# A graph kernel on eight cores: row scalings of the tail moved from VectorE to ScalarE, loads in one queue in another order, sums on GpSimd later, new orders on four engines

## The diff under test

- Loads: the adjacency of group 0 comes in two halves at the head of SyncE's queue, then the first weights, W2 and Wa, x of group 0, the adjacency of group 1 and the rest. ScalarE issues only the diagonals. The mask of group 0 is made in two halves, each behind its own load, and `bias_columns` comes later in VectorE's order.
- The first spread uses all 128 rows (`sel` and `DROW` are padded with zeros); one warm-up matmul and the `idles` call are left out.
- GpSimd forms A + I and x + bias only after VectorE's last list split; the guard's sum is taken by the accumulator of ScalarE's exp, and the verdict's matmul has 28 columns in place of 128 and stands ahead of `tail_out(3)`.
- For tails 0 and 1 (graphs 0 to 5), ScalarE forms U and the output; VectorE forms the small factors `scales` and `shifts`.
- The last store is issued by ScalarE, and the outputs lie in DRAM tail by tail, with the rows of a tail contiguous.
- TensorE, ScalarE and VectorE have new orders throughout, and the banks new owners.

```diff
-WARM = 6
+WARM = 5
...
 TAILS = len(TAIL_GRAPHS)
+STORES = [0, 1, 3, 2]
...
-FIRST_SUM = [(1, 0), (0, 1), (5, 0), (0, 1)]
-LAST_SUM = [(3, 1), (4, 0), (0, 1), (5, 1)]
+FIRST_SUM = [(0, 0), (0, 1), (0, 1), (0, 1)]
+UNFIT = FLAGS * GRAPHS + TAILS
+LAST_SUM = [(3, 0), (4, 0), (5, 0), (5, 1)]
...
+SCALED = (0, 1)
 TAIL_DVE = ["stats1", "moments1", "U", "stats2", "moments2", "norm2"]
 TAIL_ACT = ["log", "root1", "rstd1", "root2", "rstd2"]
+SCALED_DVE = ["stats1", "moments1", "scales", "stats2", "moments2", "shifts"]
+SCALED_ACT = ["log", "root1", "rstd1", "U", "root2", "rstd2", "norm2"]
...
-        sel = sb("sel", [OWN, SLOTS, HALVES, NG])
+        sel = sb("sel", [P, SLOTS, HALVES, NG])
...
-        DROW = sb("diag_rows_sb", [OWN, P])
+        DROW = sb("diag_rows_sb", [P, P])
...
-        unfit, steepest_, flagged_ = sb("unfit", [P, P]), sb("steepest", [P, P]), sb("flagged", [P, FLAGS * GRAPHS])
+        unfit, steepest_ = sb("unfit", [P, UNFIT]), sb("steepest", [P, TAILS])
...
+        def done(t, name):
+
+            on_act = name in (SCALED_ACT if t in SCALED else TAIL_ACT)
+            steps = (SCALED_ACT if on_act else SCALED_DVE) if t in SCALED else (TAIL_ACT if on_act else TAIL_DVE)
+            return (act_tail if on_act else dve_tail)[t], at(steps, 0, name)
...
+        def stored(t):
+
+            mine = out[TAIL_GRAPHS[t][0] * P:(TAIL_GRAPHS[t][-1] + 1) * P, :]
+            return mine.rearrange("(p n) c -> p (n c)", n=len(TAIL_GRAPHS[t]))
+
+        def store(eng, t):
+            eng.wait_ge(*done(t, "norm2"))
+            eng.dma_start(stored(t), of(OUT, t)).then_inc(s_out, 16)
+
+        def adjacency(eng, h):
+            if h == 0:
+                eng.wait_ge(s_A[0], 16)
+                eng.wait_ge(s_A[1], 16)
+            else:
+                eng.wait_ge(s_A[2], 16)
...
-            eng.dma_start(A[0][:, :, :], adjT[:, 0:W]).then_inc(s_A[0], 16)
+            for pair in (0, 1):
+                eng.dma_start(A[0][:, 2 * pair:2 * pair + 2, :], adjT[pair * P:(pair + 1) * P, :]).then_inc(s_A[pair], 16)
+            eng.dma_start(CF[:, :], first).then_inc(s_first, 16)
+            eng.dma_start(CW[:, 0:2 * P], w2a).then_inc(s_w2, 16)
+            eng.dma_start(XT[0][:, :, :], xT[0:P, :]).then_inc(s_XT[0], 16)
+            eng.dma_start(A[1][:, :, :].rearrange("p (b a) c -> p b (a c)", b=2),
+                          adjT[2 * P:4 * P, :].rearrange("(b p) c -> p b c", b=2)).then_inc(s_A[2], 16)
             eng.dma_start(B2R[:, :], b2).then_inc(s_b2, 16)
-            eng.dma_start(XT[0][:, :, :], xT[:, 0:W]).then_inc(s_XT[0], 16)
-            eng.dma_start(A[1][:, :, :], adjT[:, W:2 * W]).then_inc(s_A[1], 16)
-            eng.dma_start(XT[1][:, :, :], xT[:, W:2 * W]).then_inc(s_XT[1], 16)
+            eng.dma_start(XT[1][:, :, :], xT[P:2 * P, :]).then_inc(s_XT[1], 16)
             eng.dma_start(WD2T, wd2T).then_inc(s_wd2, 16)
-            eng.dma_start(CW[:, 2 * P:5 * P], weights[:, 2 * P:5 * P]).then_inc(s_w3, 16)
+            eng.dma_start(CW[:, 2 * P:5 * P], weights).then_inc(s_w3, 16)
             eng.dma_start(BGR[:, :], bg).then_inc(s_bg, 16)
-            for t in range(TAILS):
...
-                eng.wait_ge(dve_tail[t], at(TAIL_DVE, 0, "norm2"))
-                eng.dma_start(out[:, bass.ds(TAIL_GRAPHS[t][0] * P, len(TAIL_GRAPHS[t]) * P)], of(OUT, t)).then_inc(s_out, 16)
+            for t in STORES[:-2]:
+                store(eng, t)
+
+            eng.wait_ge(s_verdict, 1)
+            flagged = eng.value_load(verdict[0:1, 0:1])
+            store(eng, STORES[-2])
...
-                eng.wait_ge(dve_tail[t], at(TAIL_DVE, 0, "U"))
+                eng.wait_ge(*done(t, "U"))
...
-                eng.wait_ge(s_judged, 3)
-                eng.matmul(bank("bad")[0:1, 0:P], onesw[:, 0:1], unfit[:, :], start=True, stop=True).then_inc(fills("bad"), 1)
+                eng.wait_ge(s_judged, 2)
+                eng.matmul(bank("bad")[0:1, 0:UNFIT], onesw[:, 0:1], unfit[:, :], start=True, stop=True).then_inc(fills("bad"), 1)
...
             spread(0)
-            idles("deg0", 1)
             degrees(0)
             lin1(0)
-            project(0)
             degrees(1)
             project(1)
+            bd_product()
             turn("direct", 0)
+            centred()
             starts(0)
+            project(0)
+            spread(1)
             lin2(0, 0)
-            spread(1)
             lin2(0, 1)
-            bd_product()
-            centred()
-            starts(1)
-            look_up(0, 0, 0)
             turn("direct", 1)
-            look_up(0, 1, 0)
             lin1(1)
             spread(2)
-            list_features(0, 0)
+            look_up(0, 0, 0)
+            look_up(0, 1, 0)
+            messages(0, 0, 0)
...
+            folded()
...
+            tail_out(0)
             tail_lin1(1)
             residual(1, 0)
+            lin2(5, 1)
+            tail_lin2(1, 0)
             lin2(5, 0)
-            tail_lin2(1, 0)
-            tail_out(0)
             messages(4, 0, 3)
+            messages(4, 0, 2)
             messages(5, 1, 3)
             messages(5, 0, 2)
             tail_lin1(3)
+            tail_out(1)
+            tail_lin1(2)
             residual(3, 0)
-            tail_out(1)
-            messages(4, 0, 2)
-            messages(0, 1, 2)
+            residual(2, 0)
             tail_lin2(3, 0)
-            tail_lin1(2)
-            residual(2, 0)
             tail_lin2(2, 0)
+            count_bad()
             tail_out(3)
-            count_bad()
             tail_out(2)
...
-                eng.activation(of(UE, t), bank(stay)[:, 0:len(TAIL_GRAPHS[t]) * P], ACT.Exp).then_inc(empties(stay), 1)
+                eng.activation(of(UE, t), bank(stay)[:, 0:len(TAIL_GRAPHS[t]) * P], ACT.Exp, accum_out=steepest_[:, t:t + 1])\
+                   .then_inc(empties(stay), 1)
...
+            def act_support(t):
+                eng.wait_ge(*done(t, "scales"))
+                for j, g in enumerate(TAIL_GRAPHS[t]):
+                    last = eng.activation(U[:, g, :], twin(t, j)[1], ACT.Copy, scale=scales[:, g:g + 1])
+                last.then_inc(act_tail[t], 1)
+
+            def act_norm2(t):
+                eng.wait_ge(*done(t, "shifts"))
+                for g in TAIL_GRAPHS[t]:
+                    last = eng.activation(OUT[:, g, :], R2[:, g, :], ACT.Identity, bias=shifts[:, g:g + 1], scale=rstd[1][:, g:g + 1])
+                last.then_inc(act_tail[t], 1)
...
-            eng.dma_start(DROW[:, :], diagonal).then_inc(s_diag, 16)
-            eng.dma_start(CF[:, :], first).then_inc(s_first, 16)
-            eng.dma_start(CW[:, 0:2 * P], weights[:, 0:2 * P]).then_inc(s_w2, 16)
+            eng.wait_ge(s_drow, 1)
+            eng.dma_start(DROW[0:OWN, :], diagonal).then_inc(s_diag, 16)
             eng.preload_act_table_set("natural_log_exp_and_others")
+            negatives(0)
+            make_choose()
+            squares(0)
             exp_bias()
-            squares(0)
-            negatives(0)
             gauss(0)
+            negatives(1)
             copy_degrees(0)
-            make_choose()
+            exp1(0, 0)
             exp1(0, 1)
...
             def mask(h):
-                eng.wait_ge(s_A[h], 16)
                 eng.wait_ge(s_not, 1)
-                eng.tensor_tensor(OFF[h], A[h][:, :, :], notI[:, :].unsqueeze(1).broadcast_to([P, GRAPHS, P]), ALU.mult).then_inc(s_mask, 1)
+                for pair in (0, 1):
+                    eng.wait_ge(s_A[pair], 16)
+                    some = slice(2 * pair, 2 * pair + 2)
+                    last = eng.tensor_tensor(OFF[h][:, some, :], A[h][:, some, :], notI[:, :].unsqueeze(1).broadcast_to([P, 2, P]), ALU.mult)
+                last.then_inc(s_mask, 1)
 
             def rank(h, stage):
                 wanted = (s_mask, h + 1) if stage == "top" else (dve_rank[h], at(RANK, 0, stage) - 1)
...
             def support(t):
                 if t == 0:
                     eng.wait_ge(s_deg, 4)
-                eng.wait_ge(act_tail[t], at(TAIL_ACT, 0, "rstd1"))
+                eng.wait_ge(*done(t, "rstd1"))
+                if t in SCALED:
+                    eng.tensor_tensor(scales[:, own(t)], rstd[0][:, own(t)], DINV[:, own(t)], ALU.mult).then_inc(dve_tail[t], 1)
+                    return
                 for j, g in enumerate(TAIL_GRAPHS[t]):
                     last = eng.tensor_scalar(U[:, g, :], twin(t, j)[1], rstd[0][:, g:g + 1], DINV[:, g:g + 1], ALU.mult, ALU.mult)
                 last.then_inc(dve_tail[t], 1)
 
             def biased(t):
+                if t in SCALED:
+                    eng.wait_ge(*done(t, "U"))
                 if t == 0:
                     eng.wait_ge(s_bg, 16)
                 for b, graphs in enumerate(pairs(t)):
...
                 last.then_inc(empties(stay), 1)
 
             def norm2(t):
-                eng.wait_ge(act_tail[t], at(TAIL_ACT, 0, "rstd2"))
+                eng.wait_ge(*done(t, "rstd2"))
+                if t in SCALED:
```

(158 more changed lines are left out.)

200 lines of the change are left out of this document (85 added, 115 removed), and 16 rows, old and new, of the table STAYS.

## The program it belongs to

```python
def reference(x, adj, W1, b1, W2, b2, Wa, Wd1, bd1, Wd2, bd2, weight, bias):   # x, adj: 64 graphs x 128 x 128, fp32
    # first layer: a filter for each edge from its length (64 Gaussians -> 128), summed over the neighbours
    diff = adj[:, :, :, None] - offsets                       # 64 offsets from 0 to 5
    g = jnp.exp(coeff * diff * diff)
    h = ssp(jnp.einsum('bijg,fg->bijf', g, W1) + b1)          # ssp(x) = softplus(x) - ln 2
    Wf = jnp.einsum('bijf,gf->bijg', h, W2) + b2
    rf = jnp.einsum('bjd,fd->bjf', x, Wa)
    Am = adj[:, :, :, None]
    y = jnp.einsum('bjf,bijf->bif', rf, Wf * Am * Am)
    y = ssp(jnp.einsum('bif,df->bid', y, Wd1) + bd1)
    x = layernorm(x + jnp.einsum('bid,ed->bie', y, Wd2) + bd2)
    # second layer: graph convolution with the normalised adjacency
    a = adj + eye
    d = a.sum(axis=2) ** -0.5
    out = jnp.einsum('bnm,bme->bne', d[:, :, None] * a * d[:, None, :], jnp.einsum('bnd,de->bne', x, weight)) + bias
    return layernorm(x + out)
```

## The kernel as it stood

| | before |
|---|---|
| time, median of 3 runs | 78.21 us (77.21 to 78.25) |
| the profiled execution | 76.82 us, span 75.0 us on the slowest core |
| busy, of the span | PE 86%, PEld 68%, DVE 67%, ACT 67%, POOL 27% |
| chain of work that ended last | PE 53%, DVE 21%, ACT 6%, DMA 6%, issue 4%, POOL 2% |
| loads, from issue to landing | adjacency 256 KB x2 4.9 us, x 256 KB x2 5.6 us, first weights 102 KB 4.6 us |
| stores, from issue to landing | 256 KB 2.4 us, 128 KB 1.8 us, 64 KB x2 2.5 us |

### Profiler output for the unedited kernel

How to read it: one execution, slowest core, us unless ns; L and a number is a source line. 1 busy time by engine, 2 the same in 40 slices (tenths; PEclk the granted TensorE clock), 3 DMA queues, 4 the chain that set the end, 5 groups by cost and what they waited for, 6 DMA issues and landing times.

```text
span 75.0 us, 1457 instructions; the slowest of 8 cores (73.4 to 75.0 us)
## 1 busy us (share of the span) xinstructions
PE 64.2 (86%) x427; PEld 51.0 (68%) x427; DVE 50.0 (67%) x226; ACT 49.9 (67%) x113; POOL 20.2 (27%) x53
## 2 busy tenths in 40 slices
PE   3999998599999999899999999999999999826000
PEld 1298577588499993899588955699999997413000
DVE  2107999999999999999700430004489999997700
ACT  0608669689999999988399859987735045560400
POOL 6899682920005910000000000072004000290000
PEclk9999999999999999999999999999999999995555
DMA  0699700000000000000000000000000000032030
GB/s 1 140 272 235 249 0 0 4 0 0 0 9 0 0 4 0 0 0 0 9 0 0 0 0 0 0 0 0 0 0 13 0 0 0 0 144 70 9 76 3
DMA packets 2042, 2.32 MB, mean 31 GB/s; under 512 B 232, under 2 KB 1392, under 8 KB 2032
## 3 DMA queue, kind: packets, MB, share of 16 engines
q1 hardware_dynamic: 1728, 1.97, 8.7%
q10 hardware_dynamic: 304, 0.24, 1.5%
HBM read 1.68 MB, written 0.52 MB: 29 GB/s over the span
## 4 chain that ended last, share of the span: by engine, by line
PE 53%; DVE 21%; ACT 6%; DMA 6%; issue 4%; POOL 2%; ACTq 1%; POOLq 0%
PE bank L455 15%; PE bank L438 12%; DMA first_weights<-first 6%; DVE hot L988 4%; PE bank L429 4%; PE bank L485 4%; PE bank L476 4%; DVE left L911 3%; PE bank L467 3%; DVE ranks L918 3%; DVE Z L1005 2%; PE bank L495 2%; PE bank L368 2%; ACT dist L687 2%; ACT listed L692 1%
## 5 line engine op out<-in xcount | busy, mean ns | idle before, releaser
L1333 POOL TENSOR_TENSOR steepest<-steepest,UE 128x128 f32<-128x128 f32 x8 | 3.7, 457 | 35.8 <-ACT UE L722 35.0
L438 PE MATMUL bank<-later_weights,H 128*128 128x128 f32 x96 | 12.7, 277 | 0.0
L438 PEld LDWEIGHTS bank<-later_weights,H 128*128 128x128 f32 x96 | 11.8, 192 | 0.4
L1005 DVE TENSOR_TENSOR Z<-bank,RF 128x512 f32<-128x512 f32 (+1 forms) x10 | 5.8, 578 | 8.4 <-PE bank L438 8.4
L455 PEld LDWEIGHTS bank<-hot,Z 128*128 128x128 f32 x80 | 9.6, 192 | 2.1 <-issue 2.0
L455 PE MATMUL bank<-hot,Z 128*128 128x128 f32 x80 | 10.3, 278 | 0.4 <-DVE Z L1005 0.4
L657 ACT ACTIVATE EX<-bank,first_weights 128x512 f32<-128x512 f32 x12 | 7.9, 697 | 3.1 <-PE bank L429 3.1
L665 ACT ACTIVATE H<-EX,halfc 128x512 f32<-128x512 f32 x12 | 8.8, 731 | 1.0 <-PE bank L438 0.9
L672 ACT ACTIVATE bank<-b_rows 128x512 f32<-128x512 f32 x12 | 7.3, 615 | 0.3 <-DVE Z L1005 0.3
L429 PE MATMUL bank<-G,first_weights 64*128 64x512 f32 x24 | 7.4, 698 | 0.0
L988 DVE TENSOR_SCALAR hot<-rows,ranks,squareD 128x128 f32<-128x128 f32 x24 | 7.1, 362 | 0.0
(11 more groups left out here) (149 smaller groups left out, 129.2 us busy)
## 6 DMA issues: line engine op xcount, KB each, us to landing
A<-adjT SPq DMA_DIRECT2D x2, 256.0 KB, 4.9
XT<-x_features SPq DMA_DIRECT2D x2, 256.0 KB, 5.6
out_nodes<-OUT SPq DMA_DIRECT2D x1, 256.0 KB, 2.4
later_weights<-weights SPq DMA_DIRECT2D x1, 192.0 KB, 5.9
later_weights<-weights ACTq DMA_DIRECT2D x1, 128.0 KB, 5.6
out_nodes<-OUT SPq DMA_DIRECT2D x1, 128.0 KB, 1.8
out_nodes<-OUT SPq DMA_DIRECT2D x2, 64.0 KB, 2.5
first_weights<-first ACTq DMA_DIRECT2D x1, 102.0 KB, 4.6
```

What stands on the lines that cost most here:

```text
L438: last = eng.matmul(bank(stay)[:, bass.ts(p, P)], H[i][:, bass.ts(p, P)], W2T, start=False, stop=p == SLOTS - 1, skip_group_check=True)
L1005: last = eng.tensor_tensor(into, from_, rf, ALU.mult)
```

## Forecast, written ahead of the run

Bound by VectorE's ranking chain until the first transposition, TensorE and VectorE together in the middle, then a latency chain in which VectorE never rests: 78.2 - 2.3 (head) - 1.2 (tail) - 0.4 (end) + 0.5 (middle) = 74.8 us, between 72.8 and 77.2.

## Measured

The kernel now needs 7.5% less time.

The changed kernel takes 72.44 us (median of 4 runs, 71.84 to 73.49) against 77.91 us before: a ratio of 0.925, 95% interval 0.910 to 0.940, or 5.5 us less. The forecast was 74.8 us, 3.1 us less. The profiled execution took 71.92 us (76.82 before), with a span of 70.2 us on its slowest core (75.0 before).

The account below looks back on a forecast made before the run.

Parts of the forecast that it names:

- The head: Up to TensorE's dense work: mask near 5.3 us, first transposition 3 us or more sooner; 2.3 us counted for TensorE's start.
- GpSimd's sums: In the head: with A + I moved away, VectorE's four subtractions, 2.36 us beside it, lose 1.2 us more.
- The middle: 20 to 30 us, TensorE, VectorE, ScalarE nearly full: moves as a whole, hardly shrinks; new orders may add 0.5 us waits.
- The clock: Within the rival, in the head: without the filler matmul TensorE's clock rises later, so the head gains nothing.
- The rival: Late loads ahead of lookups and a later clock: no head gain, middle waits cost 2 us, 80 us; slower over 2%: 0.07.
- The tail: From 60 us: ScalarE takes U and outputs of six graphs from full VectorE, verdict's matmul leaves the chain; together 1.2 us less.
- The end: After the computation ends at 71.07 us: both last stores queue on SyncE; two queues save about 0.4 us.

## Review

### Why the prediction was wrong: right direction and head, middle and end mis-sized, the tail with the wrong sign

The forecast was 74.8 us (72.8 to 77.2), measured 72.44 us, under the lower end of that range, and 5.5 us less than before where 3.1 to 3.4 was forecast. **The main cause of the gain is that TensorE, which bounds the kernel, ends its last message sum 3.8 us sooner** (59.5 against 63.3 us, medians of eight cores): up to there it is busy for 57.7 us in place of 60.4, as its first matmuls reach full speed sooner, the filler and one warm-up matmul are gone (1.0 us) and eight matmuls of the tails have moved behind it; and from the first matmul on it is idle for 0.6 us in place of 1.5. Three parts bring 2.9 of the 3.8 us together: the new loads, GpSimd's two sums (A + I and x + bias) moved late, and the first spread over 128 rows. The rest of the gain is the stores, 1.2 us. With the new loads, late sums, new stores and full rows alone, all old orders kept, the median span was 69.85 us against 69.75 us of the whole change and 74.5 us before (by the times, a ratio of 0.941 without an interval against 0.925).

- **The head, forecast 2.3 us sooner: right.** The mask's second half started at 4.69 us (5.3 forecast, 7.72 before), and the first transposition at 11.62 us in place of 13.94 on the slowest core, 2.3 us, and 2.9 us by the medians. VectorE had the operand ready 4.3 us sooner; TensorE's own early matmuls took up the rest.
- **GpSimd's sums, forecast 1.2 us of VectorE's time in the head: the mechanism was right, its reach was missed.** The four subtractions fell from 2.36 to 1.68 us, 0.7 us. Part of the effect lies later: beside x + bias, 3.19 us of GpSimd from 23 us on in the kernel before, two of four comparisons of VectorE took 0.49 and 0.71 us where 0.33 is usual. The forecast left this out. With the sums put back early in the changed kernel, the ratio rose from 0.925 to 0.962 and the last message came 2.2 us later, 0.9 us of it by the first transposition and the rest behind it.
- **The middle, forecast to hardly shrink and to gain 0.5 us of new waits: this step failed.** From the first transposition to the last message it is 0.8 us shorter (48.5 against 49.35 us), an error of 1.3 us. TensorE's idle time there, 0.47 us in the kernel before, 0.4 us of it a wait for VectorE's products, is gone, and no new wait came. With the new loads, late sums and new stores alone, under the old orders, it is gone as well; with the sums early in the changed kernel 0.83 us of it is back. What the other 0.35 us is, with the matmuls in another order, stays open. A row with 9.82 busy of 10 us was taken as full, though it had part of this idleness in it.
- **The clock, put only into the rival, with the wrong sign.** The rival had TensorE's speed rise later without the filler matmul. It rose sooner: four matmuls of 512 columns took 1.13 to 1.52 us on all eight cores, 1.73 to 2.08 us before. The padding of the first spread from 8 to 128 rows does it: with 8 rows in the changed kernel they took 1.66 to 2.08 us, the last message came 1.3 us later, and the ratio was 0.947. The forecast did not ask what the padding was for.
- **The tail, forecast 1.2 us shorter: the step with the wrong sign.** From the last message to the last output the slowest core took 7.78 us before and 8.02 us after. VectorE was busy for 8.00 of 8 us there, but a chain of latencies over ScalarE, VectorE and TensorE set the time, and ScalarE's outputs of graphs 4 and 5 (0.77 us) came to stand in it. Moving the scalings to ScalarE helps earlier: with them back on VectorE this chain is 7.33 us, but the last message ends 1.3 us later, as the products come late. The net is 0.65 us. The verdict's matmul did leave the chain, as forecast. This error of 1.45 us hid part of the others: without it the forecast would have missed by more.
- **The end, forecast 0.4 us: the term was too small by a factor of three.** From the last output to the end of the span it was 3.93 us and is 2.18 us on the slowest core (3.44 and 2.21 by the medians), 1.2 to 1.75 us less. The forecast priced only the queueing of the second issue, 0.4 us. In the kernel before the second issue stood 0.9 us behind the first (71.10 and 72.0 us), with the verdict read between; now it stands with the last output. And the small stores landed after 2.5 us, now after 1.7 to 1.9 us. With the old stores put back alone, the median was 3.39 us again and the ratio 0.953.

The strongest rival, new waits of TensorE for late loads in the single queue, did not show in the changed kernel. Late loads can do this under the new order, though: with the loads of before the first weights reached ScalarE at 7.80 us, TensorE waited 0.8 us on one core and 3.3 us on the slowest, and the ratio was 0.973.

The parts do not add up. Undone one at a time in the changed kernel, stores, sums, loads, rows and ScalarE's share cost 0.028, 0.036, 0.047, 0.021 and 0.016 of the time, about 0.15 in all, where the whole change gains 0.075. All five lean on the changed kernel's ratio with its interval of 0.015 to either side. A likely reading, which no run tests, is that each part unblocks a chain that runs beside the others, so that undoing one gives back what the others had won. The full rows took 1.3 us off the median span once the new loads, late sums and new stores were in. Added to the kernel before by themselves they gave 0.6%, within the measurement; but that kernel also had two loads swapped, and its first spread started 1.1 us later, so it does not show that the rows are worth nothing there.

Left open: which of queue, order of the last two stores, layout and verdict read shortens the end; where between 0 and 1.2 us the worth of the new orders, ScalarE's share, the verdict's place and the missing filler lies; and what besides the rows sets the moment at which TensorE's speed doubles.

### What to carry to other kernels

List the idle pieces of the bounding engine and what ends each before calling a stage full: of 1.6 us here, 1.13 us was one wait in the head, and 0.47 us lay in stretches that were 97 and 98% busy and could be had too. Move GpSimd's work away from where VectorE is full, and count some of the operations beside it at up to double time. When the head is a run of matmuls at half clock, see by their durations when the speed doubles on each core, and ask of every padding or filler what it does to that. Take an engine's busy share in a tail for no proof that it bounds it: follow the chain of waits, and ask what the moved work will stand in front of.

### What the hardware showed unexpectedly

- In the changed kernel, matmuls over 8 rows put off the doubling of TensorE's speed that the same matmuls over 128 rows allowed: the eight matmuls of the degrees behind them took 2.08 us on all eight cores with 8 rows, and 1.06 to 1.92 us with 128. The granted clock read 1.00 in both. It is no fixed rule: in the kernel before with the new loads, late sums and new stores, which has one more warm-up matmul, three cores ran the 8-row spread itself in 1.17 to 1.50 us.
- In the kernel before with the new loads, late sums and new stores, the cores' last messages end between 59.79 and 62.61 us. The first ran at full speed from the spread at 3.92 us on (eight matmuls in 1.17 us), the last only from about 12 us (eight matmuls in 2.01 us from 10.18, the next eight in 1.06 us); from the first transposition to the last message both take 48.7 to 48.8 us.
- A load of 4 KB decides the start of the first spread, and its landing varies: the spread started between 3.37 and 4.28 us on the cores of the changed kernel, and up to 5.45 us in another kernel with the same load (the one with VectorE's scalings).
- Beside GpSimd's x + bias only some of VectorE's instructions grow: of four equal ones in one such stretch two took 0.62 to 0.70 us and two 0.34 us, on each of eight cores.
